# The lead of an adaLN block: loads, set-up work and the first step sizes put in another order

## The chip, the cores and the metric
One core of a Trainium2 chip runs the kernel. The metric is device time in microseconds (us), the median of three runs. The engines named below: PE is TensorE (PEld its weight loads), DVE is VectorE, ACT is ScalarE, POOL is GpSimd, and SP is SyncE, which here only issues transfers. ACT issues transfers too, on a queue of its own.

## The reference
The block has two halves over a float32 input x of 2 x 2048 tokens by 256 channels. A condition c (2 x 256) gives six modulation rows per batch:

```
mod = (silu(c) @ wmod) as 6 rows: sa, ca, ga, sb, cb, gb        # wmod is 256 x 1536
ga, gb = bounded: sign kept, magnitude at least 0.25
h = layernorm(x) * (1 + ca) + sa
x = x + ga * (ssm_block(h) + h)
h = layernorm(x) * (1 + cb) + sb
x = x + gb * (shared_ffn(h) + top1_of_8_experts(h))
```

ssm_block: layer norm with weights; a projection to 96 channels; a depthwise convolution of 3 taps and silu (u); from u a projection to 6 + 16 + 16 rows, which are the raw step sizes dt, B and C; delta = 0.001 * softplus(dt @ dtW + bias); then for each of 96 channels and 16 states a scan over 2048 steps, state = exp(delta * A) * state + delta * B * u, y = sum over states of state * C; y + D * u is projected back to 256.

## The kernel before
**Tiling.** Tokens lie on the partitions for the norms, channels for the scan. A unit is one tile of 128 tokens of each batch; there are 16 units. The 2 x 96 channels are packed on the partitions as two halves, X = 0 (128 rows) and X = 1 (64 rows, two states at a time). The sequence goes in 4 chunks of 512 steps; a chunk has 24 scan tiles, 16 for X = 0 and 8 for X = 1. The walk over a chunk is a loop of 24 slots on each engine (`walk`, `slot`), and in each slot stands one scan tile and a piece of other work: the next chunk's convolution and projections (`pro_slot`), in walk 0 also units 7 to 15 (from slot 0, one every second slot), in later walks the projection back and the ffn.

**Order.** There is no planner: each engine's list is written out by hand, an engine works it off in order, and engines meet at counting semaphores. An engine that waits holds everything behind it in its list.

**The lead** is what stands ahead of walk 0. For a unit i: DVE `unit_h` (L992) makes the modulated first norm and the statistics of the second, POOL `unit_root` (L517) a power of -0.5, DVE `unit_nm` (L1019), ACT `unit_z` (L689), PE `unit_t` (L1485) transposes, ACT `unit_zev` (L699) evicts, PE `unit_in` (L1494) projects, ACT `unit_xev` (L706) evicts. Units 0 to 4 are enough for chunk 0's convolution (`conv`, L1508; `conv_out`, L715). Units 5 and 6 come before walk 0 too. `stats_x` (L979) makes the statistics of x, in two groups: units 0 to 4, and 5 to 15; POOL takes the power of each group (L546).

**Set-up in the lead.** PE transposes the projection weights (L1481, L1712 to L1720, L1732) and DVE copies them out of PSUM (L1075, L1094 to L1099, L1115). PE `mods` (L1467) computes the modulation rows: pair 0 (sa, ca) first, then pairs 1 (ga, sb) and 2 (cb, gb) of both batches; DVE copies them (L1121 to L1124), and `bound_gate` (L1025) bounds ga, which `unit_gated` (L523, POOL) multiplies into units 0 to 3. The bounded gb and the product of ga with the output weights (L1140) are first needed by slot 14 of walk 0 and by walk 1.

**The first step sizes.** After the convolution come five items (`item`, `item_out`): B, C, dt, and dt's two projections D0 and D1, one per half. `split_first`, `split_copy`, `split_second` cut B into three bf16 parts. `step_size`, `log_in`, `logs`, `step_sum` make softplus as max(v,0) + log(1 + exp(-|v|)) for both halves together. `dl(0, X)`, where the step sizes are written, lies over tiles of H that units 0 to 3 must have left, so `step_size` waits for POOL's gated sums of units 0 to 3 (L752). Then `decays` (L788, ACT) computes exp(delta * A) of scan tile 0 and DVE runs the first scan (L1179). ACT's list has `unit_xev(6)` between `decays(0, 0)` and the walk, which begins with `decays(0, 1)`.

**Loads.** SP issues x of units 0 to 4, modulation pair 0 (WM), the constants, the small weights (`sm`, 23 transfers), modulation pairs 1 and 2 (L427, 1 MB), the selector (L428), x of units 5 to 15 (L430). ACT issues its small weights (`sa`, 28 transfers, 4 of A_log last). Each waiter waits for the whole count `sm` or `sa`.

## Time and profile before

| | us |
|---|---|
| median of 3 runs | 776.63 (776.24 to 776.76) |
| the profiled execution, its own time | 779.57 |
| its span | 777.7 |
| busy: PE / DVE / ACT / POOL | 609.7 / 559.8 / 336.6 / 425.7 |

The span runs from the first to the last instruction on the core; the execution's own time holds 1.9 us around it. Busy times are sums over the span and don't say what bounds a stage. The four walks have 96 scans (L1179) of 1.28 us, from 112.8 us to 489.8 us; then come the rest of the shared ffn, the routing and the experts, up to 777.7.

### The profile page before, as it was taken

Reading aid. Unit: us, or ns where it says so; the run is one execution under the profiler, and the core shown is the slowest. Engines: PE = TensorE matmul, PEld = TensorE weight load, DVE = VectorE, ACT = ScalarE, POOL = GpSimd, SP = SyncE. Lnnn points to the kernel's source line nnn. Section 1 sums busy time; section 2 is a strip of 40 time slices with the busy share of each in tenths; the row PEclk is TensorE's granted clock in tenths of the full one; section 3 lists DMA queues with packets and bytes.
Section 4 is the critical chain, followed back from the end, with each engine's and each line's share of the span. In section 5 each row is a group of like instructions: output and inputs, shape, how many; then the busy total and the mean of one; then the engine's idle time right before and its main releaser. Section 6 shows DMA issues by size and latency. Waiting matters only on the chain.

```text
span 777.7 us, 11064 instructions
## 1 busy us (share of the span) xinstructions
PE 609.7 (78%) x3187; PEld 358.0 (46%) x3232; DVE 559.8 (72%) x1130; ACT 336.6 (43%) x704; POOL 425.7 (55%) x431
## 2 busy tenths in 40 slices
PE   2577047787688668898678987989969999999994
PEld 1452034433233224454344544556545666666662
DVE  4647569898877767787899988765883666566664
ACT  0224345668743546445745455335413333333330
POOL 1103718664599645887567667534007766666622
PEclk9599557999888689999989999999988999999998
DMA  6801102323346634365347655892304323222310
GB/s 170 238 0 30 56 2 80 99 68 105 112 145 199 199 96 135 103 182 153 123 155 254 185 153 176 305 428 80 136 29 133 97 79 85 81 79 89 85 37 15
DMA packets 58157, 96.76 MB, mean 124 GB/s; under 512 B 11976, under 2 KB 29651, under 8 KB 56980
## 3 DMA queue, kind: packets, MB, share of 16 engines
q1 hardware_dynamic: 49540, 81.32, 32.4%
q0 software_dynamic: 5616, 14.43, 6.4%
q10 hardware_dynamic: 2944, 0.30, 0.3%
q8 instruction: 30, 0.49, 0.3%
q14 instruction: 27, 0.22, 0.1%
HBM read 70.58 MB, written 26.35 MB: 125 GB/s over the span
## 4 chain that ended last, share of the span: by engine, by line
PE 43%; DVE 16%; ACT 8%; issue 8%; POOL 4%; DMA 1%; DVEq 0%; POOLq 0%; ACTq 0%
PE PS L1618 9%; PE PS L1619 9%; PE PS L1617 8%; DVE WR L1179 5%; PE PS L1568 4%; PE PS L1624 3%; DVE PS L1172 3%; POOL WR L566 2%; PE PS L1511 1%; PE PS L1521 1%; PE PS L1559 1%; PE PS L1611 1%; ACT WR L796 1%; DVE av L1234 1%; DMA out<-yb,idout 1%
## 5 line engine op out<-in xcount | busy, mean ns | idle before, releaser
L566 POOL TENSOR_TENSOR WR<-WR 128x512 f32<-128x512 f32 x96 | 124.1, 1295 | 79.5 <-DVE WR L1179 74.3
L1179 DVE TENSOR_TENSOR_SCAN WR<-WR,PS 128x512 f32<-128x512 f32 x96 | 122.9, 1280 | 15.4 <-issue 6.7
L1568 PE MATMUL PS<-WR,CST 128*128 128x512 f32 x192 | 110.9, 662 | 3.2 <-POOL WR L566 3.0
L796 ACT ACTIVATE WR<-H,WR 128x512 f32<-128x512 f32 x96 | 68.8, 718 | 49.2 <-DVE WR L1179 49.0
L1559 PE MATMUL PS<-WR 96*128 96x512 bf16 x96 | 40.6, 425 | 50.9 <-DVE WR L1179 49.2
L1441 DVE TENSOR_TENSOR av<-sg,PS 128x512 f32<-128x512 f32 x39 | 26.8, 688 | 65.4 <-ACT sg L951 65.4
L612 POOL DMA_INDIRECT H<-xs,idin x39 | 39.6, 1015 | 58.9 <-DVEq L1350 47.4
L629 POOL DMA_INDIRECT out<-yb,idout x39 | 39.3, 1009 | 52.1 <-DVE yb L1455 38.9
L1172 DVE TENSOR_TENSOR PS<-H,PS 128x512 f32<-128x512 f32 x96 | 65.8, 686 | 0.0
L951 ACT ACTIVATE sg<-PS 128x512 f32<-128x512 f32 x39 | 23.3, 597 | 86.4 <-PE PS L1619 86.4
L1618 PE MATMUL PS<-WR,hT 128*128 x156 | 59.6, 382 | 1.2 <-issue 0.2
L1619 PE MATMUL PS<-WR,hT 128*128 x156 | 59.6, 382 | 0.0
L1617 PE MATMUL PS<-WR,hT 128*128 x137 | 52.2, 381 | 0.0
L1503 PE MATMUL PS<-av,WR 128*128 128x128 f32 x192 | 31.3, 325 | 24.1 <-ACT av L704 17.5
L1559 PEld LDWEIGHTS PS<-WR 96*128 96x128 bf16 x96 | 9.6, 100 | 84.4 <-DVE WR L1179 73.2
L1624 PE MATMUL PS<-CST,av 128*128 128x128 f32 x284 | 43.8, 278 | 4.2 <-DVE aT L1421 3.9
L1568 PEld LDWEIGHTS PS<-WR,CST 128*128 128x128 f32 x192 | 40.0, 213 | 12.5 <-POOL WR L566 6.3
L619 POOL DMA_INDIRECT H<-xr,idin x39 | 37.8, 969 | 11.9 <-issue 11.6
L1503 PEld LDWEIGHTS PS<-av,WR 128*128 128x128 f32 x192 | 28.9, 233 | 33.4 <-ACT av L704 26.8
L1624 PEld LDWEIGHTS PS<-CST,av 128*128 128x128 f32 x284 | 35.5, 143 | 17.5 <-DVE av L1415 4.6
L1617 PE MATMUL PS<-WR,aT 128*128 x156 | 42.5, 273 | 1.1 <-DVE yb L1452 1.1
L1617 PE MATMUL PS<-WSh,aT 128*128 128x256 bf16 x128 | 36.6, 286 | 8.3 <-DVE LG L1228 6.3
(248 smaller groups left out, 1567.2 us busy)
## 6 DMA issues: line engine op xcount, KB each, us to landing
WR<-crows SPq DMA_DIRECT2D x64, 192.0 KB, 3.3
WR<-wsp SPq DMA_DIRECT2D x8, 1536.0 KB, 13.8
WR<-crows SPq DMA_DIRECT2D x64, 128.0 KB, 3.2
WR<-in_L_ffn_gate_up_proj SPq DMA_DIRECT2D x32, 256.0 KB, 3.2
wsp<-yb SPq DMA_DIRECT2D x24, 256.0 KB, 2.1
wsp<-WR SPq DMA_DIRECT2D x24, 256.0 KB, 2.1
WR<-crows SPq DMA_DIRECT2D x64, 64.0 KB, 3.3
WR<-in_L_ffn_down_proj SPq DMA_DIRECT2D x16, 256.0 KB, 3.1
```

The costliest lines, as they stand in the source:

```text
L566: nc.gpsimd.tensor_tensor(g[:, k % 2, :], hs[:, k % NH, :], cs[:, k % NCS, :], ALU.mult).then_inc(S["g"], 1)
L612: gp.indirect_dma_start(out=H[:, t % NBUF, :], out_offset=None, in_=xs[:, :], in_offset=bass.IndirectOffsetOnAxis(ap=idin[:, t:t + 1], axi ...
L796: nc.scalar.activation(dA[:, k % 2, :], dl(c, X), ACT.Exp, scale=Apar[:, i:i + 1]) \
L1172: ch.link(V.tensor_tensor(PS[:, i % 2, :], ww(c, X), PS[:, i % 2, :], ALU.mult))
L1179: V.tensor_tensor_scan(hs[:, k % NH, :], dA[:, k % 2, :], PS[:, i % 2, :], state[:, i:i + 1], ALU.mult, ALU.add).then_inc(S["sc"], 1)
L1503: last = T.matmul(PS[:, 7, X * P:(X + 1) * P], winT[:, m, k, :], zT[:, i % 2, b, k, :], start=(j == 0), stop=(j == n - 1))
L1559: T.matmul(PS[:, i % 2, :], sel[0:SR, i, :], parts(c, SR), start=True, stop=True) \
L1568: T.matmul(PS[:, 3, :], ident, g[:, (c * NTILE + i) % 2, :], start=(i in (0, NA)), stop=(i in (NA - 1, NTILE - 1))).then_inc(S["y"], 1)
L1617: T.matmul(o, lhs[:, 0, k, :], wh(k), start=(k == 0), stop=False)
L1618: T.matmul(o, lhs[:, 0, k, :], wl(k), start=False, stop=False)
L1619: last = T.matmul(o, lhs[:, 1, k, :], wh(k), start=False, stop=(k == n - 1))
L1624: last = T.transpose(PS[:, 6, k * P:(k + 1) * P], av[:, p, k * P:(k + 1) * P], ident)
```

## The change
Lists are reordered, and some instructions merged; nothing is computed differently but for the two fused forms in `bound_gate`.

- Loads: SP's first four small loads count on `s1`; PE's first transposes wait for `s1` alone and `sm` is waited for ahead of L1706. Modulation pairs 1 and 2 go on ACT's queue, behind 9 small loads (`sa`), ahead of the other 19, which count on `s2`. On SP x of units 5 and 6 goes ahead of the selector, x of units 7 to 15 behind it. `stats_x` has three groups: 0 to 4, 5 and 6, 7 to 15.
- DVE: `unit_h(0)` and `unit_h(1)` stand ahead of waits for PE; the copies out of PSUM are merged (16 into 7, and 6 scalings into 2). The output weights are evicted by ACT (2 copies). The convolution's diagonal matrices (`dg`) are made by POOL in one product.
- `mods`: pair 1 of both batches ahead of unit 4, pair 2 after the items of chunk 0.
- Items are in the order dt, B, D0, C, D1; in all walks too, with the slots of the split and of C's rows moved by 1 (walk 0) or by 3 and 1.
- Step sizes of chunk 0: half X = 0 first; each half waits only for the two units under it; half 1's sum is in slots 1 and 2 of walk 0 (DVE). `bound_gate` of gb goes to slot 4, the product with the output weights to slot 6.
- ACT: `decays(0, 0)` ahead of `unit_zev(5)`. PE: the broadcasts of B ahead of unit 5.
- One wait is new at the end: PE's first expert tile waits for all 8 weight reloads (`wrl`, L498).

```diff
 # SP
-            sp.dma_start(WM[:, :, CH:3 * CH], wv[:, :, CH:3 * CH]).then_inc(S["wm1"], 16)
-            sp.dma_start(SELF[0:SR, :], selc).then_inc(S["sl"], 16)
-            for b in range(B):
-                sp.dma_start(R[:, b * NU + LEAD_U:(b + 1) * NU, :], xv[:, b, LEAD_U:NU]).then_inc(S["xb"], 16)
+            for i0, i1, which in ((LEAD_U, WALK_U, "xb"), (WALK_U, NU, "xc")):
+                for b in range(B):
+                    sp.dma_start(R[:, b * NU + i0:b * NU + i1, :], xv[:, b, i0:i1]).then_inc(S[which], 16)
+                if which == "xb":
+                    sp.dma_start(SELF[0:SR, :], selc).then_inc(S["sl"], 16)
...
 # POOL
+            gp.wait_ge(S["ax"], 1)
+            roots_x(0)
+            for i in range(LEAD_U):
+                unit_root(i)
+            gp.wait_ge(S["s2"], 16 * TAP_DMAS)
+            nc.gpsimd.tensor_tensor(dg, ident.unsqueeze(1).unsqueeze(1).to_broadcast([P, 2, 3, P]),
+                                    par[:, :, 0:3].unsqueeze(3).to_broadcast([P, 2, 3, P]), ALU.mult).then_inc(S["m2"], 1)
             gp.wait_ge(S["gates"], 1)
             unit_gated(0)
             unit_gated(1)
+            roots_x(1)
+            unit_root(LEAD_U)
             split_first(0)
-            unit_root(LEAD_U)
+            split_second(0)
+            roots_x(2)
             unit_gated(2)
-            split_second(0)
             unit_gated(3)
             unit_root(LEAD_U + 1)
...
 # ACT
+            act.wait_ge(S["wo"], 1)
+            nc.scalar.activation(woutT[:, 0:2, :].rearrange("p m d -> p (m d)"), PS[:, 0, :], ACT.Copy).then_inc(S["woe"], 1)
+            nc.scalar.activation(woutT[:, 2, :], PS[:, 1, 0:D], ACT.Copy).then_inc(S["woe"], 1)
             unit_z(4)
...
-            item_out(0, 0, 0)
-            item_out(0, 1, 1)
-            item_out(0, 2, 3)
+            item_out(0, I_DT, 5)
+            item_out(0, I_B, 3)
+            item_out(0, I_D0, 0)
+            step_abs(0, 0)
+            step_exp(0, 0)
             split_copy(0)
-            item_out(0, 3, 5)
-            item_out(0, 4, 0)
+            item_out(0, I_C, 5)
+            item_out(0, I_D1, 1)
+            step_abs(0, 1)
+            step_exp(0, 1)
+            step_max(0, 0)
+            step_log(0, 0)
+            step_max(0, 1)
+            step_log(0, 1)
             unit_z(5)
-            step_size(0)
+            decays(0, 0)
             unit_zev(5)
             unit_xev(5)
-            logs(0)
             unit_z(6)
             unit_zev(6)
-            decays(0, 0)
             unit_xev(6)
             walk(slot, 0, 1)
...
 # DVE, from the wait for mev on
+            mods_out(1, 0, 1)
             bound_gate(MODA[:, :, GA, :])
             v.sem_inc(S["gates"], 1)
             v.wait_ge(S["xb"], 16 * B)
-            stats_x(LEAD_U, NU)
+            stats_x(*GROUPS[1])
             v.wait_ge(S["sl"], 16)
             ch.link(V.tensor_copy(sel[0:SR, :, :].rearrange("p t c -> p (t c)"), SELF[0:SR, :]))
             v.sem_inc(S["b0"], 1)
+            unit_h(5)
+            v.wait_ge(S["xc"], 16 * B)
+            stats_x(*GROUPS[2])
+            unit_nm(5)
+            unit_h(6)
             v.wait_ge(S["a0"], 2)
             ch.link(V.tensor_scalar(Apar[:, :], Apar[:, :], -0.001, None, ALU.mult))
-            unit_h(5)
-            bound_gate(MODB[:, :, GB - 3, :])
-            unit_nm(5)
-            for m in range(3):
-                ch.inc(V.tensor_tensor(woutT[:, m, :], woutT[:, m, :], MODA[:, int(m > 0), GA, :], ALU.mult))
             ch.link(V.tensor_copy(wrp[:, 0, :, :], wrT[:, :, :]))
             ch.link(V.tensor_tensor(wrp[:, 1, :, :], wrT[:, :, :], wrp[:, 0, :, :], ALU.subtract))
             log_in(0)
-            unit_h(6)
-            step_sum(0)
-            step_u(0)
+            v.wait_ge(S["mev"], 2)
+            mods_out(2, 3, 0)
+            step_sum(0, 0)
+            step_u(0, 0)
             unit_nm(6)
...
 # PE, after unit 4
             pe.wait_ge(S["m2"], 1)
-            pe.wait_ge(S["e1"], 3)
             conv(0, 0, 5)
             conv(0, 1, 3)
+            item(0, I_DT, 5)
+            item(0, I_B, 3)
+            pe.wait_ge(S["e1"], 2)
+            item(0, I_D0, 0)
+            item(0, I_C, 5)
+            item(0, I_D1, 1)
+            pe.wait_ge(S["pv"], I_D0 + 1)
+            mods(0, 2, 3)
+            mods(1, 2, 0).then_inc(S["mev"], 1)
+            pe.wait_ge(S["b0"], 2)
+            pe.wait_ge(S["bs"], 1)
+            pe.wait_ge(S["e1"], 3)
+            bcast_B(0, 0)
+            pe.wait_ge(S["pv"], ITEMS)
+            bcast_B(0, 1)
             unit_t(5)
             unit_in(5)
...
             unit_t(6)
             unit_in(6)
             walk(slot, 0, 1)
```

`step_abs`, `step_max`, `step_exp` and `step_log` are `step_size` and `logs` of one half. `step_max(n, X)` waits for 4 (X + 1) gated tiles where `step_size` waited for 8. `bound_gate` has 4 instructions where it had 6. DVE's `log_in` waits for `split_second`.

## Rows read from the trace of the kernel before

**Rows 1.** Stretches: us, busy (x instructions) per engine, granted clock, DMA share, GB/s.

```profile
80.00:90.00 10.00, 1.12 (x4) 0.72 (x4) 8.84 (x11) 2.76 (x5) 9.84 (x12) 0.50 0.17 56
117.33:206.33 89.00, 68.34 (x253) 35.31 (x253) 80.57 (x142) 57.95 (x123) 56.09 (x57) 0.93 0.27 87
```

**Rows 2.** Timeline of ACT: start, us, what [idle before, its releaser].

```profile
84.69 0.63 ACT L748 ACTIVATE WR<-WR 64x512 bf16<-64x512 f32 x1 [10.49 <-POOL WR L536]
92.76 1.15 ACT L755 ACTIVATE WR<-WR 128x512 f32<-128x512 f32 x2 [5.32 <-issue]
107.77 1.09 ACT L696 ACTIVATE sg<-H,nm,rs 128x256 f32<-128x256 f32 x2 [3.76 <-DVE nm L1022]
110.68 1.28 ACT L796 ACT_TABLE_LOAD   x1
114.19 1.33 ACT L796 ACTIVATE WR<-H,WR 128x512 f32<-128x512 f32 x2
```

**Rows 3.** Timeline of POOL.

```profile
13.43 1.98 POOL L546 TENSOR_TENSOR WR<-WR,expo 128x10 f32<-128x10 f32 x1 [13.00 <-DVE WR L990]
71.53 5.28 POOL L546 TENSOR_TENSOR WR<-WR,expo 128x22 f32<-128x22 f32 x1 [26.70 <-DVE WR L990]
76.78 1.41 POOL L527 TENSOR_TENSOR tmp<-H,WR 128x256 f32<-128x256 f32 x2
91.29 1.39 POOL L530 TENSOR_TENSOR R<-R,tmp 128x256 f32<-128x256 f32 x2
```

**Rows 4.** Timeline of DVE.

```profile
23.68 0.87 DVE L1000 SCALAR_TENSOR_TENSOR H<-R,WR,PS 128x256 f32<-128x256 f32 x2 [0.16 <-DVE WR L1075]
26.24 0.17 DVE L1017 TENSOR_SCALAR rs<-mv 128x2 f32<-128x2 f32 x1
62.50 7.28 DVE L984 BATCH_NORM_STATS2 WR<-R 128x6 f32<-128x256 f32 x22
71.28 0.18 DVE L990 TENSOR_SCALAR WR<-WR 128x22 f32<-128x22 f32 x1
71.36 1.75 DVE L1132 CAST WR<-WR 96x3072 bf16<-96x3072 f32 x1
86.04 2.15 DVE L1140 TENSOR_TENSOR WR<-WR 128x256 f32<-128x256 f32 x3
112.80 1.28 DVE L1179 TENSOR_TENSOR_SCAN WR<-WR,PS 128x512 f32<-128x512 f32 x1 [4.47 <-ACT WR L796]
117.34 1.28 DVE L1179 TENSOR_TENSOR_SCAN WR<-WR,PS 128x512 f32<-128x512 f32 x1
```

**Rows 5.** Timeline of PE.

```profile
20.61 1.51 PE L1481 MATMUL PS<-CST,H 128*128 128x128 f32 x6 [5.00 <-DMA H<-in_L_attn_x_proj_W]
23.63 2.72 PE L1706 MATMUL PS<-WR 128*128 128x1 f32 x12 [1.50 <-DVEq L1077]
39.05 1.58 PE L1503 MATMUL PS<-av,WR 128*128 128x128 f32 x12 [1.29 <-ACT WR L712]
47.27 3.72 PE L1469 MATMUL PS<-H,WR 128*128 128x512 f32 x8
61.85 5.39 PE L1511 MATMUL PS<-WR 128*128 128x512 f32 x12 [0.81 <-ACT WR L712]
97.95 2.93 PE L1503 MATMUL PS<-av,WR 128*128 128x128 f32 x12 [9.33 <-ACT av L704]
```

**Rows 6.** DMA issues of the first 130 us: KB each, us to landing.

```profile
H<-in_L_wmod SPq DMA_DIRECT2D x1, 1024.0 KB, 6.6
```

**Rows 7.** Queue timelines of ACT and SP: start, us of issuing.

```profile
17.43 2.60 ACTq L657 DMA_DIRECT2D WR<-in_L_attn_A_log  x4
493.92 18.66 SPq L498 DMA_DIRECT2D WR<-wsp  x8
```

**Rows 8.** One line of the code, L1034: ns min/median/max, start.

```profile
L1034 DVE TENSOR_TENSOR WR<-aT x1: 693/693/693, 61.7 to 61.7; 128x512 f32<-128x512 f32 x1
L1034 DVE TENSOR_TENSOR MODB<-aT x1: 1777/1777/1777, 83.7 to 83.7; 128x512 f32<-128x512 f32 x1
```

More of the change, by code:

```diff
@@ L49 @@
 ITEM_AT = {0: (10, 11, 12, 13, 14), 1: (2, 5, 8, 11, 14), 2: (2, 5, 8, 11, 14)}
-SPLIT_AT = {0: 12, 1: 4, 2: 4}
-ROWS_C_AT = {0: 14, 1: 12, 2: 12}
+SPLIT_AT = {0: 13, 1: 7, 2: 7}
+ROWS_C_AT = {0: 15, 1: 13, 2: 13}
+TAP_DMAS = 19
 ITEMS = 5
+I_DT, I_B, I_D0, I_C, I_D1 = range(5)
 assert NTILE == 3 * U
@@ L393, in _, with small @@
         def _(sp):
-            def small(dst, src):
-                sp.dma_start(dst, src).then_inc(S["sm"], 16)
-                SMALL["sm"] += 16
+            def small(dst, src, which="sm"):
+                sp.dma_start(dst, src).then_inc(S[which], 16)
+                SMALL[which] += 16
             xv = x.rearrange("b (j p) d -> p b j d", p=P)
@@ L409, in _ @@
             sp.wait_ge(S["z0"], 1)
[L410 to L413 removed]
+            small(inR[0:DI, 0, :], inW, "s1")
+            small(inR[DI:P, 1, :], inW[0:D1A, :], "s1")
+            small(inR[0:D1B, 2, :], inW[D1A:DI, :], "s1")
+            small(inR[D1B:P, 2, :], inW[D1A:DI, :], "s1")
             for k in range(KD):
@@ L654, in _, with small @@
             nc.scalar.activation(scT[:, :, :], cT[:, :, :], ACT.Silu).then_inc(S["a0"], 1)
-            def small(dst, src):
-                act.dma_start(dst, src).then_inc(S["sa"], 16)
-                SMALL["sa"] += 16
+            def small(dst, src, which="sa"):
+                act.dma_start(dst, src).then_inc(S[which], 16)
+                SMALL[which] += 16
             act.wait_ge(S["z0"], 1)
@@ L992, in unit_h @@
             def unit_h(i):
-                if i == 0:
-                    v.wait_ge(S["sq1"], 1)
-                if i == LEAD_U:
-                    v.wait_ge(S["sq1"], 2)
+                for m in range(3):
+                    if i == GROUPS[m][0]:
+                        v.wait_ge(S["sq1"], m + 1)
                 n0 = ch.n
@@ L1041, in log_in, with step_sum, step_u @@
                         .then_inc(S["wl"], 1)
[L1043 to L1055 removed]
+            def step_sum(n, X):
+                v.wait_ge(S["mx"], n * 2 + X + 1)
+                v.wait_ge(S["sp"], n * 2 + X + 1)
+                ch.link(V.tensor_tensor(dl(n, X), dl(n, X), cv[:, X, :], ALU.add))
+                V.tensor_tensor(dl(n, X), dl(n, X), et[:, X, :], ALU.subtract).then_inc(S["dlt"], 1)
+            def step_u(n, X):
+                v.wait_ge(S["dlt"], n * 2 + X + 1)
+                v.wait_ge(S["u"], n * 2 + X + 1)
+                ch.link(V.scalar_tensor_tensor(ww(n, X), dl(n, X), 0.001, uu(n, X), ALU.mult, ALU.mult))
             def pro_slot(c, n, j):
@@ L1059, in pro_slot, with mods_out @@
                     log_in(n)
-                if j == STEP:
-                    step_sum(n)
-                if j == STEP_U:
-                    step_u(n)
+                for X in range(2):
+                    if j == STEP:
+                        step_sum(n, X)
+                    if j == STEP_U:
+                        step_u(n, X)
+                if c == 0 and j == STEP_X1:
+                    step_sum(0, 1)
+                if c == 0 and j == STEP_X1 + 1:
+                    step_u(0, 1)
+                if c == 0 and j == BOUND_GB:
+                    bound_gate(MODB[:, :, GB - 3, :])
+                if c == 0 and j == SCALE_OUT:
+                    v.wait_ge(S["woe"], 2)
+                    for m in range(3):
+                        ch.inc(V.tensor_tensor(woutT[:, m, :], woutT[:, m, :], MODA[:, int(m > 0), GA, :], ALU.mult))
+                    ch.wait()
+            def mods_out(j, bank0, bank1):
+                for b, bank in ((0, bank0), (1, bank1)):
+                    if j == 1:
+                        ch.inc(V.tensor_copy(MODA[:, b, GA, :], PS[:, bank, 0:D]))
+                        ch.inc(V.tensor_copy(MODB[:, b, SB - 3, :], PS[:, bank, D:2 * D]))
+                    else:
+                        ch.inc(V.tensor_scalar(MODB[:, b, CB - 3, :], PS[:, bank, 0:D], 1.0, None, ALU.add))
+                        ch.inc(V.tensor_copy(MODB[:, b, GB - 3, :], PS[:, bank, D:2 * D]))
+                ch.wait()
+                v.sem_inc(S["e1"], 1)
             v.wait_ge(S["xa"], 16 * B)
-            stats_x(0, LEAD_U)
+            stats_x(*GROUPS[0])
             v.wait_ge(S["m0"], 1)
@@ L1087, in _ @@
             v.sem_inc(S["m1"], 1)
-            unit_h(1)
             unit_nm(1)
@@ L1522, in item @@
                 else:
-                    pe.wait_ge(S["pv"], n * ITEMS + 3)
-                    last = T.matmul(PS[:, bank, :], wdtT[0:B * RK, k - 3, :], dr[0:B * RK, :], start=True, stop=True)
+                    pe.wait_ge(S["pv"], n * ITEMS + I_DT + 1)
+                    last = T.matmul(PS[:, bank, :], wdtT[0:B * RK, int(k == I_D1), :], dr[0:B * RK, :], start=True, stop=True)
                 last.then_inc(S["pi"], 1)
```

191 lines of the change are left out of this document (74 added, 117 removed).

## The prediction

> **What bounds the kernel now.** I read the granted clock and busy shares by stretch first, then the timelines of ACT, POOL, DVE and PE up to the second scan, last the transfers. The stretch from 117.33 to 206.33 us is walk 0 from its second scan to its last: DVE is busy 80.6 of 89.0 us, so there DVE sets the pace [rows 1]. What lies ahead of it is one serial lead: the first scan starts at 112.80 and the second at 117.34 [rows 4]. Nothing after it can start early, so a microsecond taken from the lead is one taken from the end, and one that DVE gets in walk 0 is nearly one added.
>
> Inside the lead the reader should see four waits. PE's first transposes idle 5.0 us for the last small load, though they read four loads that were issued first [rows 5]. POOL does nothing for 26.7 us until the statistics of 22 tiles are there, and then needs 5.28 us for their power [rows 3]. ACT waits 10.5 us for POOL's split of B, and 5.3 us (named "issue") until 92.76; POOL's last gated sum of unit 3 ends at 92.68, so that was the releaser [rows 2, 3]. Then units 5 and 6 pass one after the other: PE works at a granted clock of 0.50 between 80 and 90 us, that is at 1.2 of its 2.4 GHz, after having been busy 1.1 of these 10 us [rows 1]. A projection takes 2.93 us there and 1.58 us at 39 us [rows 5].
>
> **Part A, up to the convolution (61.85 us before).** PE's first six transposes move from 20.6 to the end of the first modulation products at 15.6, and DVE meanwhile makes unit 0 (2.7 us, from 23.68 to 26.41 in rows 4). L1706 still needs all the small loads, which land at 20.6 [rows 5]; so the chain starts there: 20.6 + 2.7 (L1706) + 14 transposes of 0.25 (six take 1.51) = 26.8; copy 0.6 and projection 2.9 for unit 0: 30.3; transposes 1.0, two ACT steps 1.2, projection 1.6 for unit 1: 34.1; 0.6 + 1.2 + 1.6 for unit 2: 37.5 (0.6 is 1.0 scaled by 1.58/2.93); the output weights' transposes 0.9: 38.4. ACT now evicts these (two copies, 1.1) ahead of unit 4's scaling (1.1) and unit 3's two steps (1.2): 41.8; projection 43.4; four modulation products 3.7 [rows 5]: 47.1; unit 4 the same way (0.6 + 1.2 + 1.6 + 0.6): 51.1. Convolution at 51.1 instead of 61.85. ACT issues its transfers up to 20.03 before [rows 7] and one more now, to 20.6, where unit 0 asks for it: no cost, but the cover is gone; each further microsecond of issuing would cost one. The diagonals on POOL (1.9 us, estimated as 1.5 times a 512-column product) lie beside units 3 and 4 and cost nothing. The old wait of PE for A_log is gone; what comes late next is the small loads and ACT's chain. Bounds: 1.3 us less if the first projection finds full clock; 6.5 more if projections 1 to 4 (1.35 each) and part of the products run at half clock.
>
> **Part B, to scan 0.** Modulation rows at 47.1, four copies 1.6, bounding 2.4 (four instructions, at most 0.69 each [rows 8]): gates at 51.1, before 62.35. POOL: gated sums of units 0 and 1, 2.8 each (1.41 + 1.39 [rows 3]): 56.7. Here DVE's cast of the selector, 1.75 us [rows 4], lies beside them. How much it costs POOL, the power shows: 10 columns took 1.98; with 0.16 a column, 22 would be 3.9, and with the cast beside it they took 5.28 [rows 3], so I add 1.4: 58.1. Power of 4 columns 1.0, DVE's unit 5 2.7: 61.8. Then DVE's statistics of 18 tiles: 22 took 62.50 to 71.46 [rows 4], 0.41 each, so 7.4: 69.2. Power of 18 columns 3.3: 72.5. Gated sums of units 2 and 3, 5.6, and 0.9 for what DVE does beside them: 79.0. ACT stands at half 1's maximum for them; then maximum 0.6, logarithm 0.6, unit 5's scaling 1.1, table 1.3, decay 0.7 [rows 2]: 83.3. Scan 0 at 83.4, before 112.80. The items (51.1 + 5.4 + 7.3 of products) and both exponentials are done by 69, the modulation products of pair 2 by 71, DVE's half-0 sum by 79; none is late, with 4 us and more of cover. Bounds: 2.3 less without the two additions, 2.4 more if these double.
>
> The Trainium skill ("SBUF — State Buffer", section "Who interferes with whom") has DVE's casts and scalings take the port pair shared with GpSimd for the whole instruction, so that the other blocks. The trace agrees in kind (1.4 of 1.75 us); by the full rule part B would be 0.4 us longer.
>
> **Part C, to scan 1.** Behind `decays(0, 0)` ACT's list has both units whole. Unit 5: copy 0.6, projection 2.9, eviction 0.6 and gaps, 4.2. Unit 6 from its scaling to the second decay: 107.77 to 114.19 in rows 2, 6.4. Decay 0.7. 83.3 + 11.3 = 94.6; scan 1 at 94.7, before 117.34: 22.6 us earlier. DVE's unit 7, which lay between the scans, is now in this gap. At full clock C loses 3.6; it can't get longer than its rows, which are at half clock already.
>
> **Part D, walk 0.** Into DVE's full list come: half 1's sum and product, 3 of 0.69 [rows 8], 2.1; the bounding of gb, 2.4 alone, taken as 2.7; the output weights' product, 1.6 (2.15 beside POOL [rows 4], 1.0 for three free ones estimated from half a 512-column one). Together 6.4 us; with POOL never in the way 5.5. As an upper end for the bounding stand four at 1.78, the slow one of rows 8: 7.1; with it and 2.15, D is 11.4. The new order of the items costs PE the same products; one of them moves 0.76 us between two neighbouring slots, taken as 0, within 1 either way. The splits and C's rows keep a slot of lead or more.
>
> **At the end** the wait for the weight reloads: their issue ended at 512.6 [rows 7], first expert products at 589, and they moved 12 MB; cost 0, with some 55 us of cover.
>
> **Sum.** -22.6 + 6.4 = -16.2 us. Made against the profiled execution, 779.6 gives 763.4; the median of the runs shown, 776.63, is 2.9 lower, so 760.4.
>
> **The rivals.**
> (1) Larger gain: full clock in part C and little blocking, -3.6 - 2.3: 754.5. For it: PE now has four modulation products and the items nearer to units 5 and 6. Against: some 8 us idle still stand between, and after such idling the clock read 0.50 [rows 1]. 17%.
> (2) Half clock in the lead's first part, +6.5: 766.9. For it: L1481 to the first projections ran slow. Against: the work is packed closer. 14%.
> (3) The large load on ACT's queue is in flight beside SP's small ones; 1 MB took 6.6 us to land [rows 6] with others, and if half of that falls on the small loads, part A starts 3.3 later: 763.7. Against: before, transfers were thin between 13 and 16 us. 8%. The Trainium skill ("DMA: Bandwidth & Descriptors", section "Issuing engines are not separate DMA queues") says transfers of all issuing engines interleave on the same 16 DMA engines, which speaks for this one.
> (4) DVE's added work in walk 0 is held up by POOL each time (11.4 instead of 6.4): 765.4. 8%.
> (5) Only the convolution's 10.75 us are gained because the statistics, powers and gates don't overlap as listed; less 6.4: 772.3. 7%.
> (6) Slower: C's rows. They now come one item later, and SP's list is in order: `rows_c` holds the spreads and weight fetches behind it. If C's copy is late for SP by a round trip to memory and back (some 6.5 us: the copies' write and the first spread) in each of three walks, 19.5 us are lost: 779.9. It decides from a copy more than 3 slots (11 us) late, since SP spreads three tiles ahead; the lists show one slot of lead. 3%.
> (7) It doesn't do what it says: the split counts and earlier gates free nothing since another wait ends last at scan 0, as much as walk 0 then gets: 776.6. Against: every wait above has its releaser in a row. 2%.
>
> **How the numbers follow.** My forecast, 760.4, has 41%; its own range is 757 to 764. The range of 8 in 10, 752 to 769, takes in (1) but for its far end, (2), (3) and (4), and leaves out (5) to (7). Faster by over 0.2% (1.6 us, about what this kernel's measurement can tell from none): 0.94; within: 0.02; slower: 0.04.
>
> **What would show it.** Right if the convolution starts near 51, POOL's gated sum of unit 3 ends near 79, ACT's wait behind half 1's maximum ends with it, scan 0 comes near 83 and scan 1 near 95 with PE at 0.50 between, and walk 0 from scan 1 to its last scan takes some 95 instead of 89 us. Part A is wrong if L1706 is late or PE's clock stays at 0.50 past 37 us; B, if statistics end off 69; D, if DVE has gaps in slots 1 to 7. The whole is wrong if scan 1 doesn't come before 105, or a later walk grows by more than 2 us.

## The result and the profile after

| | us |
|---|---|
| median before, 5 runs | 776.63 (776.24 to 779.94) |
| median after, 5 runs | 771.70 (770.09 to 772.62) |
| ratio | 0.9925, 95% interval 0.990 to 0.995 |
| profiled execution after, its own time; its span | 770.46; 768.6 |
| forecast | 760.4 (752 to 769) |

The changed kernel is faster, by 4.9 us where 16.2 were forecast, and the result lies 2.7 us above the range. Between the two profiled executions the difference is 9.1 us.

The stretches of the kernel after, in the columns of [rows 1] (length, then busy time and instructions of PE, its weight loads, DVE, ACT and POOL, then granted clock, DMA share, GB/s): gates to scan 0, scan 0 to scan 1, scan 1 to scan 24 ("walk 0" below), scan 24 to scan 95 ("walks 1 to 3"), and from there to the end. Slot 4 of a walk runs from scan 4 to scan 5, and so on.

```profile
51.80:85.72 33.92, 18.91 (x42) 6.49 (x42) 25.64 (x82) 17.18 (x26) 22.98 (x22) 0.81 0.16 49
85.72:95.63 9.91, 6.16 (x29) 4.93 (x29) 4.47 (x11) 3.91 (x10) 1.97 (x2) 0.67 0.07 26
95.63:195.30 99.67, 73.15 (x253) 38.34 (x253) 88.47 (x153) 58.91 (x125) 57.62 (x56) 0.86 0.24 76
195.30:478.79 283.49, 225.36 (x983) 115.30 (x1000) 227.76 (x357) 150.99 (x329) 202.55 (x199) 0.90 0.52 162
478.79:768.60 289.81, 263.50 (x1752) 174.29 (x1778) 180.95 (x402) 92.28 (x190) 138.06 (x145) 0.96 0.34 115
```

In [rows 1] walk 0 took 89.00 us with DVE busy for 80.57 and a granted clock of 0.93; now it takes 99.67 with DVE busy for 88.47 and the clock at 0.86. DVE got 11 instructions and 7.9 us more to do; ten of the 11 are the added work.

The timeline of the kernel after on PE, POOL, ACT and DVE in the lead (start, us, what, in brackets the idle time before and its releaser), against [rows 5], [rows 3], [rows 2] and [rows 4]:

```profile
16.00 0.82 PE L1513 MATMUL PS<-CST,H 128*128 128x128 f32 x6
21.04 2.44 PE L1739 MATMUL PS<-WR 128*128 128x1 f32 x12 [4.22 <-DMA H<-in_L_attn_x_proj_W]
43.53 4.44 PE L1501 MATMUL PS<-H,WR 128*128 128x512 f32 x8
52.08 5.39 PE L1543 MATMUL PS<-WR 128*128 128x512 f32 x12 [0.81 <-ACT WR L726]
...
53.29 2.99 POOL L535 TENSOR_TENSOR R<-R,tmp 128x256 f32<-128x256 f32 x2
59.21 1.02 POOL L550 TENSOR_TENSOR WR<-WR,expo 128x4 f32<-128x4 f32 x1
70.38 3.22 POOL L550 TENSOR_TENSOR WR<-WR,expo 128x18 f32<-128x18 f32 x1 [2.29 <-DVE WR L1026]
79.11 2.30 POOL L535 TENSOR_TENSOR R<-R,tmp 128x256 f32<-128x256 f32 x2
...
81.45 0.63 ACT L772 ACTIVATE H<-WR 128x512 f32<-128x512 f32 x1 [5.68 <-POOL R L535]
...
53.96 1.74 DVE L1163 CAST WR<-WR 96x3072 bf16<-96x3072 f32 x1
60.27 0.87 DVE L1035 SCALAR_TENSOR_TENSOR H<-R,WR,PS 128x256 f32<-128x256 f32 x2 [4.56 <-POOL WR L550]
85.72 1.28 DVE L1211 TENSOR_TENSOR_SCAN WR<-WR,PS 128x512 f32<-128x512 f32 x1 [2.32 <-ACT WR L823]
95.63 1.28 DVE L1211 TENSOR_TENSOR_SCAN WR<-WR,PS 128x512 f32<-128x512 f32 x1 [5.41 <-ACT WR L823]
```

The convolution starts at 52.08, scan 0 at 85.72, scan 1 at 95.63; before, these were at 61.85, 112.80 and 117.34. So the lead gave 21.7 us. ACT's wait ahead of half 1's maximum ended with POOL's last gated sum, as forecast.

Where the lead's gain went on DVE, the kernel after in slots 1, 4 and 6:

```profile
97.53 1.64 DVE L1081 TENSOR_TENSOR H<-H,WR 128x512 f32<-128x512 f32 x1
109.97 1.38 DVE L1066 TENSOR_SCALAR aT<-aT 128x512 f32<-128x512 f32 x1
118.85 3.80 DVE L1105 TENSOR_TENSOR WR<-WR 128x256 f32<-128x256 f32 x3
```

and on POOL beside them:

```profile
96.99 1.63 POOL L577 TENSOR_TENSOR WR<-WR 128x512 f32<-128x512 f32 x1 [6.59 <-DVE WR L1211]
109.59 1.48 POOL L577 TENSOR_TENSOR WR<-WR 128x512 f32<-128x512 f32 x1 [1.20 <-PE PS L1600]
118.45 1.27 POOL L577 TENSOR_TENSOR WR<-WR 128x512 f32<-128x512 f32 x1
119.68 1.27 POOL L606 TENSOR_TENSOR WSl<-WR,WSh 128x512 bf16<-128x512 f32 x1
120.91 1.46 POOL L577 TENSOR_TENSOR WR<-WR 128x512 f32<-128x512 f32 x1
```

The three products at L1105 take 1.27 us each, as long as the POOL instructions that stand beside them. Where the kernel after starts its scans against the kernel before: scan 1 is 21.7 us earlier, scan 3 18.9, scan 5 15.75, scan 7 12.3, scan 16 12.4, scan 17 and 24 11.0, scan 95 11.0, the end 9.1. So slots 1 and 2 cost 2.8 us, slot 4 3.2, slot 6 3.4, together 9.4; slot 16 costs 1.4, and 1.9 are lost behind the last scan. The 9.4 repeat: from scan 1 to scan 7 all ten profiles with this work in slots 1, 2, 4 and 6 took 30.4 to 31.1 us, and all eight without it there 21.1.

**Three profiles of each.** Both kernels were profiled again, twice each. Their starts and stretches, in us:

> The changed kernel once more, for the distance between one profiled execution and the median. Theory (the chance moments at which TensorE's granted clock falls decide a few us of each execution): its median is again 4 to 7 us under that of the kernel before, its scans lie within 0.5 us of the first profile up to scan 95 at 478.8, and the stretch from scan 95 to the end differs by up to 2 us with the clock's dips. Rival (the difference of 4 us between the pair of profiles, 9.1 us, and the pair of medians, 4.9 us, was a fault of the timing): median 9 us under.

> The kernel before, profiled once more. Theory: the execution profiled first (779.6) had about 3 us of clock dips more than most, so this one takes 776 to 777.5 and the difference sits in stretches with a granted clock of 0.5, not in the lead. Rival: the lead itself varies, and scan 1 comes some 3 us before 117.3.

> The changed kernel once more, for its profile alone: where PE's half-clock stretches fall behind the last scan. If they belong to the kernel, the tail takes 289.8 us with stretches near 27, 78 and 95 us after the last scan, as in its two profiles so far; if they belong to the execution, another pattern shows.

> The kernel before once more, for its profile alone. Its two profiles had tails of 288.0 and 286.0 us. If the changed kernel's longer tail belongs to the kernel, this one again takes at most 288.0; if the two times that this kernel shows (about 775.4 and 779.3 us) are half-clock stretches, the mean granted clock and the sum of slow time tell which of the two this is.

| | before | after | difference of means | forecast |
|---|---|---|---|---|
| start of scan 1 | 117.3, 115.8, 116.0 | 95.6, 96.6, 99.9 | -19.0 | -22.6 |
| scan 1 to 24 | 89.0, 90.3, 90.4 | 99.7, 102.1, 101.2 | +11.1 | +6.4 |
| scan 24 to 95 | 283.4, 282.0, 282.1 | 283.5, 283.5, 283.5 | +1.0 | 0 |
| scan 95 to the end | 288.0, 286.0, 288.3 | 289.8, 289.8, 289.8 | +2.4 | 0 |
| span | 777.7, 774.0, 776.8 | 768.6, 772.0, 774.4 | -4.5 | -16.2 |

Twelve runs of the kernel after gave 771.79 (ratio 0.9932, interval 0.991 to 0.995). The means of three agree with the medians (-4.9), so this table is the better account: it splits the missing 11.7 us into 3.6 in the lead, 4.7 in walk 0, 1.0 in walks 1 to 3 and 2.4 behind the last scan.

Of the expectations, the median's held (5.9 us under the kernel before) and so did the tail of 289.8 us with its half-clock stretches near 27, 78 and 95 us. The scans did not stay within 0.5 us of the first profile: in the second, scan 1 came 1.0 us later and scan 95 3.4, in the third 4.2 and 5.7. In the kernel before the lead varied too, by 1.6 us, and its third tail, 288.3, was over the 288.0 expected at most. So chance moves the lead and walk 0 here, and not only the tail.

### The profile page after: what moved, and what is told of

It is laid out like the page before. It is cut to its first block, busy times and chain, and to the rows that moved or that the text cites. A ratio compares the mean times of both kernels' runs of the same rounds, so it can differ in the third digit from the quotient of the medians.

```text
span 768.6 us, 11047 instructions
## 1 busy us (share of the span) xinstructions
PE 615.9 (80%) x3187; PEld 360.1 (47%) x3232; DVE 557.1 (72%) x1102; ACT 337.8 (44%) x706; POOL 430.4 (56%) x433
## 4 chain that ended last, share of the span: by engine, by line
PE 48%; DVE 24%; issue 10%; ACT 9%; POOL 6%; DMA 2%; SPq 0%; DVEq 0%; POOLq 0%; ACTq 0%
PE PS L1650 9%; PE PS L1651 9%; PE PS L1649 8%; DVE WR L1211 6%; PE PS L1600 5%; DVE PS L1204 4%; PE PS L1656 3%; PE PS L1535 3%; PE PS L1543 2%; POOL WR L577 2%; PE PS L1591 1%; ACT WR L823 1%; PE PS L1553 1%; POOL tmp L532 1%; PE PS L1643 1%
## 5 line engine op out<-in xcount | busy, mean ns | idle before, releaser
L1600 PE MATMUL PS<-WR,CST 128*128 128x512 f32 x192 | 113.6, 676 | 3.0 <-POOL WR L577 2.9
L1600 PEld LDWEIGHTS PS<-WR,CST 128*128 128x128 f32 x192 | 40.9, 217 | 12.4 <-POOL WR L577 5.9
L1649 PE MATMUL PS<-WR,aT 128*128 x156 | 42.5, 273 | 1.1 <-DVE yb L1484 1.1
L1650 PE MATMUL PS<-WR,aT 128*128 x156 | 42.5, 273 | 0.0
L1651 PE MATMUL PS<-WR,aT 128*128 x156 | 42.5, 273 | 0.0
```

The lines of the kernel that those rows point to most:

```text
L1600: T.matmul(PS[:, 3, :], ident, g[:, (c * NTILE + i) % 2, :], start=(i in (0, NA)), stop=(i in (NA - 1, NTILE - 1))).then_inc(S["y"], 1)
L1649: T.matmul(o, lhs[:, 0, k, :], wh(k), start=(k == 0), stop=False)
L1650: T.matmul(o, lhs[:, 0, k, :], wl(k), start=False, stop=False)
L1651: last = T.matmul(o, lhs[:, 1, k, :], wh(k), start=False, stop=(k == n - 1))
```

## The experiments

All edits are to the kernel after. Ratios are to the kernel before; the differences in us are to the kernel after, at 771.8 in its twelve runs and by its first profile. The kernel before, run again beside each experiment, had medians of 776.2 to 778.1, so a difference of two medians from different experiments is good to some 2 us. Experiments 1 to 3 are one execution each.

**1. The small loads waited for ahead of the first transposes.**

```diff
             pe.wait_ge(S["s1"], SMALL["s1"])
+            pe.wait_ge(S["sm"], SMALL["sm"])
```

> The changed kernel, but PE's first six transposes wait for all of SP's small loads again (landed at 21.0 us), not for the first four alone. Theory (part A is one chain from the small loads on): unit 0's weights come some 3 us later (21.0 + 0.8 + 1.1 for the copies) and so do L1739, the convolution (54.3 to 55.0), the gates and scan 1 (98 to 98.6). Rival (part A hangs on DVE's units or on ACT's issuing up to 21.4): convolution and scan 1 move by less than 1 us.

776.0. The convolution starts at 56.9 instead of 52.1, scan 1 at 101.7, 6.0 us later, both later than expected. The transposes and DVE's unit 0 are back on the path: the projections of units 0 to 2 start 2.9 to 3.0 us later, which is what was expected of the edit. The rest came behind them, 1.2 us of it at half clock: the first modulation pair took 5.15 us and unit 3's projection 2.90, where the kernel after has 4.44 and 2.44. Counting the loads apart does what it says, and is worth 3 us of the lead; the further 1.8 us at the convolution lie within what one execution differs from the next.

**2. The second modulation pair back ahead of unit 4.**

```diff
 # DVE, ahead of bound_gate
+            v.wait_ge(S["mev"], 2)
+            mods_out(2, 3, 5)
...
 # PE
             mods(1, 1, 1).then_inc(S["mev"], 1)
+            mods(0, 2, 3)
+            mods(1, 2, 5).then_inc(S["mev"], 1)
...
+            pe.wait_ge(S["e1"], 3)
             conv(0, 0, 5)
...
-            mods(0, 2, 3)
-            mods(1, 2, 0).then_inc(S["mev"], 1)
```

> The second pair of modulation products goes back ahead of unit 4, and the convolution waits for its evictions, as in the kernel before; all else as changed. Part A of the prediction: four products of 3.6 to 4.4 us and one eviction of 1.6 to 2 us fall into the chain, the convolution starts 3.6 to 5.4 us later (55.7 to 57.5) and scan 1 as much later, 99.2 to 101.0. Rival: unit 4's chain hides half of the products, then scan 1 moves by under 2 us. Second rival: PE is busier, so the items run at full clock and up to 1.5 us come back.

773.8. The convolution starts at 55.92, 3.8 us later, scan 1 at 101.04, 5.4 later, as expected. Sixteen products take 7.33 us there for eight in 4.44, 2.9 us more; the products already started 1.0 us later. Four copies of 0.4 stand ahead of the gates. Moving pair 2 took the whole length of its products off the path.

**3. The 1 MB of modulation weights back on SP's queue**, behind the small loads, the ACT issue removed.

> The 1 MB of modulation weights is issued by SP behind the small loads, as before; all else as changed. The products that read it start at 43.5 us. Theory: it lands by about 30 us from SP's queue as well, nothing waits for it, and the convolution and scan 1 stay within 0.5 us of 52.1 and 95.6. Rival 1: beside the other loads it slowed the small ones, then the first transposed units start up to 1 us earlier. Rival 2: behind it the token loads of units 5 and later land later, and the first statistics of the second group move by 2 us or more, and scan 1 with them.

769.2. The load's time from issue to landing is 5.8 us on SP's queue and 7.3 on ACT's. The convolution starts at 54.0 and scan 1 at 97.4, 1.8 us later, but not for the weights: the first transposes already started 1.3 us later (17.26), unit 1's projection took 2.90 instead of 1.58, and the products started when unit 3 was done, with no wait for a DMA. That is more than the 0.5 us expected, but this part of the change moved nothing that can be told from an execution's own spread; the three profiles of the kernel after differ by 3.0 us at the convolution and by 4.2 at scan 1.

**4. DVE's added work out of slots 1, 2, 4 and 6, all into slot 0**, before scan 1, where DVE waits 5.41 us for ACT.

```diff
-STEP_X1, BOUND_GB, SCALE_OUT = 1, 4, 6
+STEP_X1, BOUND_GB, SCALE_OUT = 0, 0, 0
...
-                if c == 0 and j == STEP_X1 + 1:
+                if c == 0 and j == STEP_X1:
```

> The changed kernel, with half 1's sum and product, the bounding of gb and the product with the output weights all in slot 0 of walk 0, between scan 0 and scan 1, where DVE idles 5.4 us for ACT's second decay. Theory (walk 0 is DVE's, and the moved work costs all of its 9.4 us there: 2.8 in slots 1 and 2, 3.2 in slot 4, 3.4 in slot 6): scan 1 comes 0 to 1 us later, scan 7 some 8.5 us earlier (117.5), the median 7.5 to 9 us lower (763 to 764). In the gap POOL is idle and the six instructions cost 5.7 us. Rival (another engine sets walk 0's pace and the shifts are its own): less than 3 us.

763.45 (ratio 0.981, 0.978 to 0.984): 8.3 us less. The timeline of DVE in this kernel, in the gap:

```profile
87.33 0.67 DVE L1080 TENSOR_TENSOR H<-H,WR 128x512 f32<-128x512 f32 x1
88.03 1.64 DVE L1081 TENSOR_TENSOR H<-H,WR 128x512 f32<-128x512 f32 x1
90.43 0.43 DVE L1064 TENSOR_SCALAR aT<-MODB 128x512 f32<-128x512 f32 x1
90.78 0.68 DVE L1065 SCALAR_TENSOR_TENSOR aT<-MODB 128x512 f32<-128x512 f32 x1
91.49 0.43 DVE L1066 TENSOR_SCALAR aT<-aT 128x512 f32<-128x512 f32 x1
92.68 1.09 DVE L1105 TENSOR_TENSOR WR<-WR 128x256 f32<-128x256 f32 x3
97.18 1.28 DVE L1211 TENSOR_TENSOR_SCAN WR<-WR,PS 128x512 f32<-128x512 f32 x1
```

With POOL idle the three products take 1.09 us instead of 3.80 and the bounding's third step 0.43 instead of 1.38. From scan 1 to scan 7 this kernel needs 21.1 us, like the kernel before; the kernel after needs 30.4. The gap before scan 1 grew by 1.1 us only. The time is as the theory had it (763 to 764). The half-1 difference (L1081) again stands beside POOL's first product and takes 1.64.

**5. The same work in slots 9 and 13**, where scans 10 and 14 wait for ACT (3.57 and 2.29 us idle in the kernel after; the first is named "issue", but ACT's decay ends at 138.85 and scan 10 starts at 138.94).

```diff
-STEP_X1, BOUND_GB, SCALE_OUT = 1, 4, 6
+STEP_X1, BOUND_GB, SCALE_OUT = 9, 13, 9
...
-                if c == 0 and j == STEP_X1 + 1:
+                if c == 0 and j == STEP_X1:
```

> All as in the changed kernel, but VectorE's added work of walk 0 moves out of slots 1, 2, 4 and 6: half 1's sum and product and the output weights' product to slot 9, the bounding to slot 13. There scans 10 and 14 wait for ScalarE (3.57 and 2.29 us idle) while in the old slots VectorE has no gap and GpSimd runs beside it. Theory: this work costs only where VectorE has no gap; scan 1 stays at 95.6, scan 9 comes 9.4 us earlier than in the changed kernel, slot 9 takes 5.4 to 6.5 us and slot 13 4.3 to 5.3, so walk 0 is 7.5 to 9 us shorter and the time some 763.5 us. Rival A: VectorE's whole list counts in walk 0, wherever the work stands: half and more of it, 5 us, comes back in slots 9 and 13, 767. Rival B: what was lost is ScalarE's and TensorE's, then the time stays at 771.8.

764.99 (0.982, 0.979 to 0.984): 6.8 us less. That excludes rival B, but lies between the theory (763.5) and rival A (767), too near to both to decide. The slots decide: scans 1 to 7 take 21.1 us again, slot 9 7.00 instead of 5.51, slot 13 6.07 instead of 4.33, so 3.2 of the 9.4 us came back, where rival A had 5 and more. Both slots took longer than the theory's 6.5 and 5.3. DVE is busy for 87.6 us of walk 0, only 0.9 less than in the kernel after, and yet the walk is 5.8 us shorter, for 7.5 to 9 expected: its busy time was not what decided, the slots' waits were. In slot 9, with POOL busy part of the time, the products took 2.05:

```profile
126.93 0.67 DVE L1080 TENSOR_TENSOR H<-H,WR 128x512 f32<-128x512 f32 x1
128.35 1.46 DVE L1086 SCALAR_TENSOR_TENSOR H<-H,WR 128x512 f32<-128x512 f32 x1
129.85 2.05 DVE L1105 TENSOR_TENSOR WR<-WR 128x256 f32<-128x256 f32 x3
145.96 1.76 DVE L1065 SCALAR_TENSOR_TENSOR aT<-MODB 128x512 f32<-128x512 f32 x1
```

**6. The old order of the items** with its split and row slots, in all walks, and then **in walk 0 alone**.

```diff
-SPLIT_AT = {0: 13, 1: 7, 2: 7}
-ROWS_C_AT = {0: 15, 1: 13, 2: 13}
+SPLIT_AT = {0: 12, 1: 4, 2: 4}
+ROWS_C_AT = {0: 14, 1: 12, 2: 12}
...
+PLACE = ((0, 1, 2, 3, 4), (2, 0, 3, 1, 4))   # chunk 0; chunks 1 to 3
...
```

> The changed kernel, with the old order of the items (B, C, dt, D0, D1) and the old slots of the split and of C's rows in the walks; chunk 0's items in the lead stay in the new order. Theory (the 1.4 us lost at scan tile 17 of walk 0 come from the new order in slots 10 to 15): scan 24 comes 1.3 us earlier (194.0) and the median is 1 to 1.5 us lower. Rival (the tile's loss is the clock's or POOL's): no change within 0.7 us.

> The old item order, split and row times in walk 0 only; walks 1 and 2 keep the new ones. e_items had all three walks and gave 766.7. Theory A: walk 0 is limited by VectorE and one broadcast comes late there, so this kernel gains the 1.4 us of tile 16 to 17 and no more: 770.4 us, walks 1 to 3 at 283.5 and the tail at 289.8. Rival B: the whole gain of e_items comes from the place of walk 0's items against what follows, then 766.7, with walks 1 to 3 at 281.5 and the tail at 288.5.

All walks: 766.65 (0.986, 0.984 to 0.989), 5.1 us less, outside both expectations (1 to 1.5 us, and none). Walk 0 alone: 770.43 (0.992, 0.990 to 0.994), theory A's figure and no different from the kernel after. So walk 0's own order is worth 1.4 us at most, and by the medians 3.8 belong to the order in walks 1 and 2. That size is uncertain: in experiment 10 the edit in all walks gave 1.7 us where it gives 5.1 here. Part of it can be placed. Behind the last scan the kernels with the new order in walks 1 and 2 took 289.7 to 289.9 us in all twelve profiles, those with the old one 286.0 to 288.5 in all six. The stretch from 27 us behind the last scan is one place, here first in the kernel after, then in the one with the old order in all walks (columns as in [rows 1]):

```profile
505.90:509.40 3.50, 3.50 (x16) 2.12 (x14) 2.17 (x5) 0.88 (x3) 2.97 (x5) 0.52 1.00 428
```

```profile
504.70:508.10 3.40, 3.40 (x23) 2.02 (x22) 2.04 (x4) 1.40 (x3) 2.91 (x5) 1.00 1.06 452
```

PE is busy throughout in both, with 16 products at a granted clock of 0.52 and with 23 at 1.00, that is at 1.2 and at 2.4 GHz. In the 3.4 us before, PE was busy for 1.52 in both, with an idle time of 1.88, and the clock read 1.00. So the same work behind the same pause met either level: a half-clock stretch lies here in all twelve profiles with the new order in walks 1 and 2 and in none of the six with the old one. Why the order two walks earlier decides this wasn't found.

Walks 1 to 3 don't follow the order: they took 279.8 to 283.5 us with the new one and 281.5 to 283.5 with the old one. They go with the time at half clock: 279.8 with 34 us of it (experiment 8), 281.5 with 41 (experiment 6), 283.5 with 55 (the kernel after).

**7. Slot 16.** The 1.4 us between scans 16 and 17 looked like the items' doing, since the kernel with the old order in walk 0 didn't have them. The kernel of experiment 3 has the new order and didn't have them either. The timeline of PE in the kernel after and in that of experiment 3:

```profile
165.13 2.93 PE L1535 MATMUL PS<-av,WR 128*128 128x128 f32 x12
167.85 0.50 PE L1591 MATMUL PS<-WR 96*128 96x512 bf16 x1
```

```profile
167.06 1.60 PE L1535 MATMUL PS<-av,WR 128*128 128x128 f32 x12
168.50 0.38 PE L1591 MATMUL PS<-WR 96*128 96x512 bf16 x1
```

and DVE's read of the sums behind it in the kernel after:

```profile
169.25 0.75 DVE L1197 SCALAR_TENSOR_TENSOR WR<-WR,PS 128x512 f32<-128x512 f32 x1 [1.43 <-PE PS L1600]
```

Unit 15's projection fell into a half-clock stretch, and PE then hadn't finished the sums of half 0. With the new order in walk 0 slot 16 took 6.7 us or more in six of eleven profiles, each time with a half-clock stretch in it, with the old one in none of seven. (In one of the six, experiment 5's, slot 15 was shorter by as much.) The new order without such a stretch took 5.4. So the price is the clock's, and the order makes it at most likelier.

**8. Decays 1 and 2 and broadcast 2 ahead of units 5 and 6.**

```diff
             decays(0, 0)
+            decays(0, 1)
             unit_zev(5)
             unit_xev(5)
+            decays(0, 2)
             unit_z(6)
```

> The changed kernel, with the decays of tiles 1 and 2 and the broadcast of tile 2 ahead of units 5 and 6 in ACT's and PE's lists. Theory (scan 1 waits for nothing but the place of its decay behind both units): scan 1 comes at 90.3 (behind unit 7 on DVE) and not at 95.6, DVE has no idle of 5.4 us, scan 3 comes 4 to 5.5 us earlier, and with walk 0 DVE's the median is 4 to 5.5 us lower. Rival (units 5 and 6, which take as long as ever, hold the walk back at its next tile): scan 3 and the median move by less than 1.5 us.

765.44 (0.987, 0.984 to 0.990), 6.4 us less for 4 to 5.5 expected, within what two medians can differ. Scan 1 comes at 89.9 and scan 3 at 100.6, 5.2 us earlier than in the kernel after. Scan 1 needed nothing of units 5 and 6; it stood behind them in ACT's list only.

**9. POOL's four gated sums first, DVE's statistics of units 7 to 15 ahead of unit 5.**

```diff
-            unit_gated(0)
-            unit_gated(1)
-            roots_x(1)
-            unit_root(LEAD_U)
-            split_first(0)
-            split_second(0)
-            roots_x(2)
-            unit_gated(2)
-            unit_gated(3)
+            for i in range(4):
+                unit_gated(i)
+            split_first(0)
+            roots_x(1)
+            split_second(0)
+            unit_root(LEAD_U)
+            roots_x(2)
```

> The changed kernel, with POOL's gated sums of units 0 to 3 all first, and DVE's statistics of units 7 to 15 ahead of unit 5. Theory (POOL's waits of 2.9, 2.2 and 2.3 us between 60 and 70 us and DVE's of 4.6 us are the two waiting for one another across part B): scan 0 at 76 to 78 (85.7), scan 1 at 87 to 89 (95.6), median 6.5 to 8.5 us lower. Rival (POOL and DVE blocking each other makes the sum of their work the bound): scan 1 moves by less than 2.5 us.

759.69 (0.979, 0.977 to 0.982), 12.1 us less for 6.5 to 8.5 expected, the largest of the single edits. Scan 1 comes 8.8 us earlier than in the first profile of the kernel after, and 10.5 earlier than in the mean of its three. The rest lies in the walks: in walks 1 to 3 PE's clock was at half for 41 us instead of 55, and they took 282.2 us instead of 283.5. POOL in this kernel:

```profile
51.73 1.41 POOL L532 TENSOR_TENSOR tmp<-H,WR 128x256 f32<-128x256 f32 x2 [12.51 <-DVEq L1157]
63.26 1.42 POOL L535 TENSOR_TENSOR R<-R,tmp 128x256 f32<-128x256 f32 x2
70.47 3.27 POOL L550 TENSOR_TENSOR WR<-WR,expo 128x18 f32<-128x18 f32 x1
```

The last gated sum ends at 64.7 instead of 81.4 us, and behind the cast nothing blocks any of them. The 18-column power starts at 70.5, where it started before (70.4), so the gated sums fit in front of it for nothing. DVE's statistics are done at 64.7 there, but the power now stands behind unit 5's root (69.67). In the kernel after POOL idled for 2.9, 2.2 and 2.3 us between powers and splits with the gated sums behind them in its list, for which ACT then waited 5.68 us. Scan 0 comes at 79.9 and scan 1 at 86.9. The two edits weren't run apart.

**10. The edits together.** Experiments 4, 8 and 9; these with 6 (old order in all walks); and the same with DVE's work in slots 9 and 13 instead of slot 0.

> The three moves together (the step work in the gap, the early decays, POOL's gated sums first). Theory: the early decays and the work in the gap want the same DVE time, so they don't add: DVE is full from scan 0 on, with 5.7 us of moved work less its blocking by POOL (3.7 us saved of 9.4). Against the changed kernel: 8 us from scan 0, 5.4 from DVE's gap, up to 3.7 from the blocking; 13 to 17 us lower, 755 to 759. Rival (units 5 and 6, now in the walk's way, set the first slots): 8 to 10 us lower.

756.72 (0.974, 0.971 to 0.976), as expected. Scan 1 comes at 92.45, not at 87: with the lead that short, the gap before scan 1 has no idle time left for the added work: it grows from 4.54 us (experiment 8) to 11.05.

> The four single edits together: the scan-gap placement of the added VectorE work, decays 1 and 2 and broadcast 2 ahead of units 5 and 6, POOL's four gated sums first, and the old order of the items. If the item order costs what it cost by itself (e_items was 5.1 us below the changed kernel) and nothing of it overlaps the other three, the time is 756.7 - 5.1 = 751.6 us, and the step from tile 16 to 17 is 5.4 us. Rival: only the 1.4 us of that step are real and the rest of e_items came from fewer half-clock stretches of PE in that one build, then 755.3. Third: the three stretches at half clock in the tail stay as in e_all (27, 78 and 95 us after the last scan); if they become two, as in e_items, 1.3 us of the gain stand in the tail.

755.01 (0.971, 0.968 to 0.973), near the rival's 755.3 and not the 751.6 of the theory. Slot 16 takes 5.41, and the part behind the last scan 288.0 instead of 289.8.

> As the kernel with the four edits together (755.0 us), but the added VectorE work stands in slots 9 and 13 instead of slot 0. If the gap before scan 1 has no room left in that kernel (scan 1 came at 92.4 there, and at 86.9 with nothing in the gap), scan 1 comes at 86 to 87.5, slots 9 and 13 absorb their work and the time is 750.0 us. Rival: the work costs in slots 9 and 13 what it cost in the gap, 755.

750.04 (0.964, 0.961 to 0.966), 3.6% less than the kernel before, with scan 1 at 85.2. The theory's figure was 750.0, but by luck in part: scan 1 came 7.2 us earlier than with the work in slot 0, more than the 5 to 6.4 expected, and slots 9 and 13 did not absorb their work but took 1.4 us more each. DVE around scan 1, where nothing waits any more:

```profile
80.68 1.28 DVE L1223 TENSOR_TENSOR_SCAN WR<-WR,PS 128x512 f32<-128x512 f32 x1
84.50 0.69 DVE L1216 TENSOR_TENSOR PS<-H,PS 128x512 f32<-128x512 f32 x1
85.22 1.28 DVE L1223 TENSOR_TENSOR_SCAN WR<-WR,PS 128x512 f32<-128x512 f32 x1
```

## Why the prediction missed

**Part A held.** Convolution forecast at 51.1, seen at 52.08 (and at 52.56 and 55.08 in the two later profiles). The small loads ended the first wait, as said; L1739 started at 21.04 for 20.6. The first modulation pair took 4.44 us for 3.7 since it began at half clock. Rival 2 priced this, and about half of it came in the third profile: there PE's clock read 0.50 from 20.3 to 40.7 us, the projections of units 1 and 2 took 2.90 each, and scan 1 came 4.2 us later. Rival 3 is out: PE's wait for the small loads ended at 21.0 with the large load on ACT's queue and at 20.6 before [rows 5], 0.4 us and not 3.3. The Trainium skill's rule that the issuing engines share the 16 DMA engines ("DMA: Bandwidth & Descriptors", "Issuing engines are not separate DMA queues") bears only on the large load itself: 7.3 us to land against 5.8; nothing waited for it.

**Part B held in its order and was 1.3 us short beyond A.** Power of 4 at 59.21 (58.1 forecast), statistics end at 70.3 (69.2), last gated sum at 81.4 (79.0), scan 0 at 85.72 (83.4). The gated sums of units 2 and 3 took 7.9 us beside DVE's `log_in` and half-0 sum, instead of 5.6 + 0.9; the upper bound named for it was 2.4 more and 1.4 came. What the prediction didn't see is that the order of the lists which it took as given left the largest reserve: experiment 9 brought scan 1 forward by 8.8 us.

**Part C was 1.4 us shorter than forecast**, 9.9 for 11.3, at a granted clock of 0.67 and not 0.50. In the third profile, at 0.55, it took 11.15. Scan 1 came at 95.63 for 94.7, and at 97.4 in the mean of three. So of the 3.6 us that are missing in the lead 0.9 stand in the first pair; the rest is what executions differ by, 1.7 in the kernel after and 1.0 in the kernel before.

**Part D is the step that failed: 10.7 us in the first pair of profiles and 11.1 in the mean, for 6.4.** It priced the added work nearly free of POOL, in slots where DVE has no wait that could hide any of it. By its terms:

- Half 1's sum and product: 2.1 forecast, 2.8 measured. One instruction of 0.69 stood beside a product of POOL and took 1.64.
- Bounding: 2.7 forecast, 3.2 measured, by one step of 1.38 for 0.43.
- Weights' product: 1.6 forecast, 3.4 for its slot measured (its own row reads 3.8). It was sized from a row at 2.15 beside POOL and an estimate of 1.0 free. Both were near (2.05 in slot 9, 1.09 free), but in slot 6 three POOL instructions follow one another without a gap, from 118.45 to 122.37, and so all three were blocked.
- Slot 16: nothing forecast, 1.4 measured: PE at half clock.

The mechanism, POOL holding DVE up, stood in rival 4, with 11.4 us and 8%. In kind it was right: the ten instructions cost 9.4 us in these slots, for 5.5 with POOL never in the way, and the forecast had allowed 0.9 for blocking. In size it was not: the rival put 7.1 us on the bounding, which took 3.2, and that its 11.4 lies near the measured 10.7 owes 1.4 to PE's clock in slot 16. My forecast treated blocking as the exception, and in walk 0 POOL was busy for 56 of 89 us [rows 1]; five of the ten instructions met it. The Trainium skill ("SBUF — State Buffer", "Who interferes with whom") says that a DVE instruction with two inputs in SBUF contends with a GpSimd instruction that reads SBUF, and that, where DVE works in a two-port mode, whoever issues first holds the shared pair for its whole instruction while the other is blocked. The traces agree: 1.27 us for each product beside POOL's of 1.27 and 0.36 without, and in the lead 1.6 us longer for a gated sum beside the cast of 1.74. I had weighed this for the cast in part B and hardly for the added work in part D, where it was worth 3 us more than I allowed.

**"The new order of the items costs 0, within 1" held for walk 0's own slots** but for slot 16 (experiments 6 and 7), and nothing was said of walks 1 and 2, nor of what stands behind the last scan: both were terms of 0 without a reason. There the kernel after loses 1.0 and 2.4 us in the mean. The 2.4 go with the order in walks 1 and 2, by what way stays open (experiment 6). The 1.0 don't: they are within what kernels of either order differ by. The new wait for the weight reloads cost nothing, as forecast. The kernel before doesn't have it and took 287.96 and 288.33 us behind the last scan; kernels with the wait, the old order and half-clock stretches at the same places took 287.93 and 288.04, to compare with the first, and 288.50, with the second.

**The offset.** The forecast was made against a profiled execution 2.9 us above the median, and this was taken off the result too. But the profile after lay 1.2 us below its own median of 771.7. One profile of each kernel is an accident of some 4 us here, a third of the miss in the medians: 11.3 = 0.9 (lead) + 4.3 (walk 0) + 1.9 (behind it) + 4.2 (offsets).

**The other rivals.** Rival 5's time, 772.3, is the nearest to the result, and its mechanism did not happen: the lead gave twice what it allows. Rival 6 is out, since walks 1 to 3 grew by 1.0 us and not by 19.5; rival 1 too, since part C gained only 1.4 us of its 3.6 and DVE was blocked. Rival 7 is out: scan 1 came 19 to 22 us earlier.

## To carry to other kernels

Before work is moved onto the engine that sets a stage's pace, look in the trace for the slot where that engine waits for another, and what stands beside it: the same ten instructions cost 9.4 us in full slots beside GpSimd, 3.2 in two slots with a wait and 1.1 in the gap ahead of the walk, and 6.5 in that same gap once the wait in it was gone. When a lead is reordered, ask of each first wait what its releaser did meanwhile: here GpSimd did nothing for 7 us with the gated sums in its list behind, and ScalarE had the decay that the scan needed behind two units that it didn't need.
